# Graph convolution passes rebuilt: scaled tables, own rows added on TensorE, one scan direction

### Which function is being tuned?

```python
# block 0: three edge convolutions; block 1: four-head attention; then
def _gcn_conv(h, W, b, src, dst, norm, n):      # block 2 twice (128->64, 64->64), block 3 twice (128->128)
    h = h @ W
    msg = h[src] * norm[:, None]                # norm = dinv[src] * w * dinv[dst], self loops included
    return jax.ops.segment_sum(msg, dst, num_segments=n) + b
# block 2
x1 = relu(_gcn_conv(x, W1, b1, ...)); x2 = relu(_gcn_conv(x1, W2, b2, ...))
x = _layernorm(x + concatenate([x1, x2], axis=1))
# block 3 (w = 1)
h = relu(_gcn_conv(x, W1, b1, ...)); h = relu(_gcn_conv(h, W2, b2, ...))
x = _layernorm(x + h)
```

### What does the change do?

Rows of a group are laid out with four consecutive rows in each partition, everywhere, in place of four tiles of 128 consecutive rows; transposes therefore write or read every fourth column. Tables are stored already multiplied by the source's factor, so passes 2 and 3 gather rows that need no scaling and passes 0 and 1 scale gathered rows by the edge weight alone. Gathered and own rows are both multiplied by the identity on TensorE and accumulate in PSUM, in place of VectorE's scaling and addition. All four passes scan backward; pass 1 reads the first half of its rows from a table that pass 0 writes, in place of a second scan. The products take the scanned columns as the stationary operand, so their result is in rows; the bias comes in as a second matmul with one row, the root of the degree. ScalarE writes relu rows with the factor of each row. Attention stores a scaled copy of its rows too. The layer norm's epsilon goes into the root as a bias.

The core of the diff (in `gcn_pass` mostly the new lines; left out are the removed ones, the per-row factors and the waits for a buffer's store, and the lines that stand deep in a function are moved eight columns to the left):

```diff
 def group_rows(table, first_row, g):
-    return table[bass.ds(first_row + g * GROUP, GROUP), :].rearrange("(j p) f -> p j f", p=P)
+    return table[bass.ds(first_row + g * GROUP, GROUP), :].rearrange("(p j) f -> p j f", p=P)
...
-        t.h1, t.h2, t.x1, t.x2, t.x3, t.z1 = (dram(f"t_{n}", [2 * ROWS, D]) for n in ("h1", "h2", "x1", "x2", "x3", "z1"))
-        t.y1 = dram("t_y1", [2 * ROWS, HID2])
+        t.h1, t.h2, t.x1, t.x2s, t.x3s, t.z1s = (dram(f"t_{n}", [2 * ROWS, D]) for n in ("h1", "h2", "x1", "x2s", "x3s", "z1s"))
+        t.y1s = dram("t_y1s", [2 * ROWS, HID2])
+        t.x2, t.x3 = (dram(f"t_{n}", [GROUPS * P, GROUP]) for n in ("x2", "x3"))
+        t.u1 = dram("t_u1", [GROUPS * P, TILES * HID2])
...
-        attention_pass(nc, c, e, r, bank, t.x1, t.x2)
-        gcn_pass(nc, c, e, r, bank, 0, t.x2, e.src_at_start, False, t.y1, None, t.x3)
-        gcn_pass(nc, c, e, r, bank, 1, t.y1, e.src_at_end, True, t.x3, t.x2, None)
-        gcn_pass(nc, c, e, r, bank, 2, t.x3, e.src_at_start, False, t.z1, None, out)
-        gcn_pass(nc, c, e, r, bank, 3, t.z1, e.src_at_end, True, out, t.x3, None)
+        attention_pass(nc, c, e, r, bank, t.x1, t.x2, t.x2s)
+        gcn_pass(nc, c, e, r, t, bank, 0, t.x2s, t.y1s, None)
+        gcn_pass(nc, c, e, r, t, bank, 1, t.y1s, None, None)
+        gcn_pass(nc, c, e, r, t, bank, 2, t.x3s, t.z1s, out)
+        gcn_pass(nc, c, e, r, t, bank, 3, t.z1s, None, out)
...
-def transpose_tiles(pe, out, rows, c):
+def of_tile(j):
+    return slice(j, GROUP, TILES)
+def rows_to_columns(pe, out, rows, c):
     for j in range(TILES):
-        at = slice(j * P, (j + 1) * P)
-        last = pe.transpose(out[:, at], rows[:, at], c.ident[:, :])
+        last = pe.transpose(out[:, of_tile(j)], rows[:, j * P:(j + 1) * P], c.ident[:, :])
+    return last
+def columns_to_rows(pe, out, columns, c):
+    for j in range(TILES):
+        last = pe.transpose(out[:, j * P:(j + 1) * P], columns[:, of_tile(j)], c.ident[:, :])
     return last
...
+def gcn_pass(nc, c, e, r, t, bank, n, table, out_table, out):
...
+    flow = slice(None, None, -1)
+    entry = slice(0, 1)
+    norm_lag = 2 if final else 1
+    bias_row = (c.l2_row[0:1, 0:HID2], c.l2_row[0:1, HID2:D], c.l3_row1[0:1, :], c.l3_row2[0:1, :])[n]
+    lane_bias_row = c.l2_row[0:1, :] if weighted else c.l3_row2[0:1, :]
+    root_degree = r.rdeg2 if weighted else r.rdeg3
+    row_scale = e.y1_scale if weighted else e.z_scale
+    sum_scale = e.out2 if weighted else e.dinv3
+    residual_table = t.x2 if weighted else t.x3
...
+        b_agg, b_product = (bank[0], bank[6]), (bank[1], bank[7])
+        nb_x, nb_hid, nb_rows, nb_y1 = bank[2:6]
...
+                wait_alone(sp, S["passed"], S["product"], g - 3)
+                sp.dma_start(degree[s][:, :], root_degree[bass.ds(at(g) * GROUP, GROUP)].rearrange("(o n) -> o n", o=1))\
+                  .then_inc(S["degree_in"][s], 16)
...
+                if n == 1:
+                    sp.dma_start(tiles(both[s][:, :])[:, :, 0:HID2], partition_runs(t.u1, at(g))
+                                 .rearrange("p (j f) -> p j f", j=TILES)).then_inc(S["plain_in"][s], 16)
+                sp.dma_start(res_rows[s][:, :], partition_runs(residual_table, at(g))).then_inc(S["res_in"][s], 16)
...
+                wait_alone(sp, S["passed"], S["rows"], g + 1)
+                sp.dma_start(group_rows(out_table, 0, at(g)), by_tile(rows[s], out_wide)).then_inc(S["stored"][s], 16)
+                if weighted:
+                    wait_alone(sp, S["passed"], S["plain_rows"], g + 1)
+                    sp.dma_start(partition_runs(t.u1, at(g)), plain[s][:, :]).then_inc(S["plain_out"][s], 16)
+                wait_alone(sp, S["passed"], S["n_y1_rows"], g + 1)
+                sp.dma_start(group_rows(out_table, NODE0, g), by_tile(n_y1_rows[s], out_wide))\
+                  .then_inc(S["n_y1_out"][s], 16)
+            g = live(i, 8)
+            if g is not None and lane:
+                s = u
                 wait_alone(sp, S["passed"], S["normed"], g + 1)
+                into = group_rows(t.x3s, NODE0, g) if weighted else group_rows(out, 0, g)
+                sp.dma_start(into, tiles(n_new[s][:, :])).then_inc(S["n_out"][s], 16)
+            if g is not None and n == 1:
+                s = u
+                wait_alone(sp, S["passed"], S["normed"], g + 1)
+                sp.dma_start(partition_runs(t.x3, at(g)), rows[s][:, :]).then_inc(S["res_out"][s], 16)
+                wait_alone(sp, S["passed"], S["scaled_rows"], g + 1)
+                sp.dma_start(group_rows(t.x3s, 0, at(g)), tiles(scaled_rows[s][:, :])).then_inc(S["stored"][s], 16)
...
+                wait_alone(pool, S["passed"], S["src_scaled"] if weighted else S["turned"], g - 3)
...
             def _(pe):
         def step(i, u):
             g = live(i, 0)
+            if g is not None and lane:
+                wait_alone(pe, S["passed"], S["n_in"][u], landed(g, u, 4, 16))
+                wait_from(pe, S["n_xT"], g)
+                rows_to_columns(pe, nb_x, n_rows[u], c).then_inc(S["n_turned"], 1)
+            if g is not None:
+                s = u % 2
+                if weighted:
+                    wait_alone(pe, S["passed"], S["src_scaled"], g + 1)
+                else:
+                    wait_alone(pe, S["passed"], S["gathered"][u], landed(g, u, 4, 16 * TILES))
+                wait_alone(pe, S["passed"], S["own_in"][u], landed(g, u, 4, 16))
+                wait_from(pe, S["agg"], g - 1)
+                from_ = src_scaled[s] if weighted else src_rows[u]
                 for j in range(TILES):
+                    of = slice(j * wide, (j + 1) * wide)
+                    pe.matmul(b_agg[s][0:wide, of_tile(j)], from_[:, of], c.ident[:, :], start=True, stop=False)
+                    last = pe.matmul(b_agg[s][0:wide, of_tile(j)], own_rows[u][:, of], c.ident[:, :],
+                                     start=False, stop=True)
                 last.then_inc(S["turned"], 1)
+            if g is not None and lane:
+                s = u % 2
+                wait_alone(pe, S["passed"], S["n_xT"], g + 1)
+                wait_from(pe, S["n_y1T"], g)
+                pe.matmul(nb_hid[0:out_wide, :], c.gcn_w[n][:, :], n_xT[s][:, :], start=True, stop=True)\
+                  .then_inc(S["n_hid"], 1)
+            g = live(i, 1)
+            if g is not None:
+                s, m = (u - 1) % 2, (u - 1) % 4
+                wait_alone(pe, S["passed"], S["agg"], g + 1)
+                pe.wait_ge(S["degree_in"][m], landed(g, m, 4, 16))
+                wait_from(pe, S["plain_rows"] if n != 2 else S["rows"], g - 1)
+                if n == 0:
+                    wait_from(pe, S["rows"], g - 1)
                 for j in range(TILES):
+                    into = b_product[s][:, j * out_wide:(j + 1) * out_wide]
+                    pe.matmul(into, agg[s][0:wide, of_tile(j)], c.gcn_w[n][:, :], start=True, stop=False)
+                    last = pe.matmul(into, degree[m][0:1, of_tile(j)], bias_row, start=False, stop=True)
+                last.then_inc(S["product"], 1)
+            g = live(i, 0)
             if g is not None and lane:
                 s = u % 2
+                wait_alone(pe, S["passed"], S["n_y1T"], g + 1)
+                wait_from(pe, S["n_sum"], g)
+                if weighted:
+                    wait_from(pe, S["n_y1_rows"], g)
+                for j in range(TILES):
+                    into = nb_rows[:, j * D:(j + 1) * D]
+                    pe.matmul(into, c.ones[0:1, :], lane_bias_row, start=True, stop=False)
+                    if weighted:
+                        pe.matmul(into[:, 0:HID2], n_xT[s][:, of_tile(j)], c.gcn_w[0][:, :], start=False, stop=False)
+                        last = pe.matmul(into[:, HID2:D], n_y1T[s][0:HID2, of_tile(j)], c.gcn_w[1][:, :],
+                                         start=False, stop=True)
+                    else:
+                        last = pe.matmul(into, n_y1T[s][:, of_tile(j)], c.gcn_w[3][:, :], start=False, stop=True)
+                last.then_inc(S["n_rows_done"], 1)
+                if not weighted:
+                    wait_from(pe, S["n_y1_rows"], g)
+                    columns_to_rows(pe, nb_y1, n_y1T[s], c).then_inc(S["n_y1_turned"], 1)
+        run_steps(pe, step, 4, 12, 1)
             @block.scalar
             def _(act):
+        def apply(g, s, some):
+            into, from_ = (rows[s], res[s]) if final else (n_new[s], n_sum[s])
+            for j in some:
+                of = slice(j * D, (j + 1) * D)
+                last = act.activation(into[:, of], from_[:, of], ACT.Identity, bias=ln[s % 2].shift[:, j:j + 1],
+                                      scale=ln[s % 2].scale[:, j:j + 1])
+            return last
         def step(i, u):
             g = live(i, norm_lag + 1)
             if g is not None:
                 s = (u - norm_lag - 1) % 2
+                act.wait_ge(S["moments"], g + 1)
+                wait_from(act, S["inverse"], g - 1)
```

(169 more changed lines are left out.)

338 lines of the change are left out of this document (91 added, 247 removed).

### What does the profiler show before the change?

The page is one execution under the profiler, slowest core; times in us unless marked ns, Lnnn a source line. Parts: engine busy times, 40 slices in busy tenths (PEclk is TensorE's granted clock), DMA queues, the critical chain, the costliest instruction groups (busy, mean ns, idle before and its releaser), DMA issues. The chain is left out here.

```text
span 9400.2 us, 136648 instructions
## 1 busy us (share of the span) xinstructions
PE 7196.1 (77%) x25919; PEld 4159.1 (44%) x25919; DVE 6318.6 (67%) x17950; ACT 4521.3 (48%) x9416; POOL 5835.3 (62%) x6504
## 2 busy tenths in 40 slices
PE   4556557999989999999899999978877667753332
PEld 3445553444444444444566666643333334431111
DVE  5777772222244445666799999988888889975554
ACT  3666663444434444555444444447763347742222
POOL 5777777777744444444455555557766556657777
PEclk7666668999999999999776776769985779975555
DMA  3333434555545554555222222228865569963332
GB/s 82 96 96 101 102 97 123 145 147 147 145 142 151 152 153 139 152 153 153 72 59 61 59 61 59 62 71 216 212 174 136 135 168 253 253 174 102 101 102 81
DMA packets 1710442, 1195.09 MB, mean 127 GB/s; under 512 B 311023, under 2 KB 1535212, under 8 KB 1710316
## 3 DMA queue, kind: packets, MB, share of 16 engines
q1 hardware_dynamic: 1554780, 956.15, 35.7%
q0 software_dynamic: 150528, 236.27, 10.7%
q10 hardware_dynamic: 5008, 1.32, 0.1%
HBM read 737.93 MB, written 464.93 MB: 128 GB/s over the span
## 5 line engine op out<-in xcount | busy, mean ns | idle before, releaser
L1427 PE MATMUL bank<-ident,gcn_summed 128*128 128x128 f32 (+1 forms) x1568 | 329.6, 349 | 1102.9 <-DVE gcn_summed L1577 1102.8
L1051 POOL DMA_INDIRECT conv_src_rows<-t_h,conv_at_src x784 | 808.3, 1031 | 305.9 <-issue 190.0
L1394 POOL DMA_INDIRECT gcn_src_rows<-t_x,gcn_at_src x784 | 810.7, 1034 | 238.9 <-issue 191.5
L1527 ACT ACTIVATE gcn_y<-bank,gcn_b 64x512 f32<-64x512 f32 (+1 forms) x392 | 268.4, 685 | 1300.4 <-PE bank L1465 1300.4
L1427 PEld LDWEIGHTS bank<-ident,gcn_summed 128*128 128x128 f32 (+1 forms) x1568 | 204.9, 163 | 1424.4 <-issue 1172.7
L1188 ACT ACTIVATE conv_phi<-bank,phi_b 128x512 f32<-128x512 f32 x588 | 404.0, 687 | 654.7 <-PE bank L1126 654.7
L692 PE MATMUL bank<-wskip,node_x1T 128*128 128x128 f32 x784 | 303.8, 491 | 506.1 <-ACT node_x1T L722 506.1
L1244 DVE SCALAR_TENSOR_TENSOR conv_hT<-bank,proj_b,conv_convT 128x512 f32<-128x512 f32 x98 | 73.6, 751 | 846.3 <-ACT conv_convT L1202 846.3
L1125 PE MATMUL bank<-conv_srcT,w_src 128*128 128x512 f32 x1176 | 606.8, 598 | 5.2 <-ACT conv_srcT L1163 3.9
L1126 PE MATMUL bank<-conv_ownT,w_own 128*128 128x512 f32 x1176 | 603.9, 595 | 0.0
L1110 PE MATMUL bank<-conv_mean,psi_w 128*128 128x512 f32 x1176 | 555.1, 594 | 2.6 <-ACT conv_convT L1202 2.6
(11 more groups left out here) (317 smaller groups left out, 20379.5 us busy)
## 6 DMA issues: line engine op xcount, KB each, us to landing
conv_inv<-inv_count SPq DMA_DIRECT2D x294, 256.0 KB
t_h<-node_h_rows SPq DMA_DIRECT2D x196, 256.0 KB
t_x<-node_x_rows SPq DMA_DIRECT2D x196, 256.0 KB, 3.7
t_h<-conv_rows SPq DMA_DIRECT2D x196, 256.0 KB
gcn_own_rows<-t_x SPq DMA_DIRECT2D x196, 256.0 KB
gcn_n_rows<-t_x SPq DMA_DIRECT2D x196, 256.0 KB
gcn_res_rows<-t_x SPq DMA_DIRECT2D x196, 256.0 KB, 3.6
node_x_rows<-x SPq DMA_DIRECT2D x98, 256.0 KB
```

Of the source, the lines that this page charges most:

```text
L1051: pool.indirect_dma_start(rows_[:, j * D:(j + 1) * D], None, table[:, :], bass.IndirectOffsetOnAxis(ap=index[:, j:j + 1], axis=0))\
L1394: pool.indirect_dma_start(src_rows[s][:, j * wide:(j + 1) * wide], None, table[:, :], bass.IndirectOffsetOnAxis(ap=at_src[u8][:, j:j + 1], ...
L1427: last = pe.transpose(b_agg[0:wide, j * P:(j + 1) * P], summed[s][:, j * wide:(j + 1) * wide], c.ident[:, :])
```

### How fast was the old version?

| what | value |
|---|---|
| time, median of 3 (lowest to highest) | 9419.12 us (9405.14 to 9421.19) |
| profiled execution, its span | 9401.96 us, 9400.2 us |
| busy, TensorE / VectorE / ScalarE / GpSimd | 77% / 67% / 48% / 62% |
| mean granted TensorE clock | 0.807 |
| DMA packets, bytes | 1,710,442, 1195.09 MB |
| of them under 512 B, under 2 KB (counted up) | 311,023, 1,535,212 |

### What was predicted before the run?

In pass 2 the bound was to move from VectorE to TensorE and ScalarE; 98 groups x (1.0 + 1.4 + 0.5) saved about 285 us, less 60 for stalls, giving 9,200 us, range 9,010 to 9,400.

### Did it help?

New time over old: 1.2645, so slower.

The changed kernel takes 11905.61 us (median of 4, 11899.89 to 11908.97) against 9416.29 us before (now the median of 4): a ratio of 1.2645, interval 1.2623 to 1.2667. It is 2,489 us slower. The profiled execution spans 11905.3 us.

The account below looks back on a forecast made before the run.

Parts of the forecast that it names:

- VectorE sheds its work and stops being the bound: Pass 2 (third pass): VectorE's 6.1 busy us a group become about 4.2; the bound moves to TensorE and ScalarE.
- 6.1 less 2.72 plus 0.6: Pass 2, VectorE per group: 6.1 us busy, less scaling, sum and masking (0.68 + 0.67 + 0.69 + 0.68), plus a PSUM copy.
- TensorE goes from 20 small and three wide matmuls a group to 32 small and one wide: Pass 2: the matmul count per group before and after, used to price TensorE's work at 4.6 to 5.4 us.
- A small one takes 0.15 us and a wide one 0.51: Pass 2: matmul prices that put TensorE's work at 4.6 us a group before and 5.4 after.
- the 6.2 us forecast: Pass 2: estimated time a group, 6.7 us before, with TensorE and ScalarE handing work to and fro inside one step.
- The first two passes become 1.0 and 1.4 us a group shorter: Passes 0 and 1: from 6.8 us a group to about 5.8 and 5.4; pass 1 loses a 1.26 us scan.
- Sixty us are lost to stalls in the chain of TensorE and ScalarE: Graph passes: 60 us taken off the gain of about 285 us for stalls in the chain TensorE, ScalarE, TensorE.
- The strided operands might make every transpose slower: Strongest counter-case: strided PSUM columns and stationary reads, TensorE stalled to 7.5 us a group, about 9,560 us; slower given 0.12.
- The last pass stays near 1,050 us: Pass 3: keeps its GpSimd transfers of 1.03 us, so its time stays near 1,050 us.
- Longer runs in the transfers give little back: Stages before the passes: long runs of 512-byte packets gain little, TensorE or VectorE holding them (both near 95% in attention).

### Why was the prediction wrong?

The kernel was forecast at 9,200 us and took 11,906. The main cause is the price of a TensorE pass in the four rebuilt passes and in attention, shown by putting back one thing after another: with the rows' layout put back, so that no stationary operand is read at every fourth column, the kernel took 10,806 us (1,100 less); with the one-row bias matmuls given stationary operands of as many rows as their neighbours' on top, 9,715 us (1,091 less with the same number of passes); with those matmuls left out, 9,385 us (330 less), 0.3% below the kernel before. So two operand shapes that change no arithmetic cost about 1,100 us each in this order, and the bias matmuls as extra passes 330. The shares depend on the order: in the graph passes, reading neighbouring columns saved 900 us with the bias matmuls there and 603 without them.

- *VectorE sheds its work and stops being the bound.* Right: in the third pass (n = 2) it went from 91% busy to a quarter (407 of 1,670 us, 4.2 us a group). The forecast had 4.2 too, though its own terms (6.1 less 2.72 plus 0.6) add up to 4.0.
- *TensorE goes from 20 small and three wide matmuls a group to 32 small and one wide, each at one price.* The instructions are counted rightly; that each is one pass is wrong, and this is the first step that failed. An f32 matmul is two passes, each with its own weight load; only a transpose is one. The kernel before showed it: a wide matmul stands 118 times in a stretch of 59 groups, a set of four transposes 240 times in one of 60. Counted so, that pass goes from 26 passes a group to 58 (5,679 in 1,670 us).
- *A small one takes 0.15 us and a wide one 0.51, 4.6 to 5.4 us a group.* Wrong, and the larger error. (By these prices the sums are 4.5 and 5.3.) The 0.15 was the price of transposes of neighbouring columns with equal rows, the 0.51 that of one of the two passes of a wide matmul. At the full clock a pass cost 0.11 us with the identity, 0.24 with a stationary operand read at every fourth column, 0.18 where products and one-row biases alternate, with neighbouring columns, and 0.30 with both. At 0.11 us the 56 narrow ones of the 58 take 6.2 us alone, and with equal rows and neighbouring columns the pass took 720 us, 7.3 a group, against 685 before. So with its bias matmuls it would not have reached the 6.2 us forecast even without the two faults.
- *The clock of that pass stays at 1.00.* It was assumed without being said, and it fell to 0.60. With the layout back it was 0.77, with equal rows too 0.99, each time with TensorE busy for at least 98% of the stretch. In the first pass it fell from 1.00 to 0.50 during the one-row biases and strided products and rose again during the products with the identity. There, equal rows gave back some 470 us, of which shorter passes account for about 155; the other 315 went with the clock (0.74 to 0.96).
- *The first two passes become 1.0 and 1.4 us a group shorter, with VectorE's work gone.* Wrong even without the two faults: with the layout back and no bias matmuls they took 786 and 685 us, against 689 and 679 before. In the first, TensorE was then busy throughout (759 of 760 us). In the second no engine was busy for more than 65%, and TensorE stood waiting for VectorE's scaled rows, 212 of 500 us; busy time alone did not set its length. Why the steps of that pass do not overlap better was not tried.
- *Sixty us are lost to stalls in the chain of TensorE and ScalarE.* Not so: the profile shows no stall of TensorE in the changed kernel (1,749.2 of 1,750 us busy in the first pass); the others waited for it.
- *The strided operands might make every transpose slower, 7.5 us a group, 9,560 us in all.* The right suspect, mis-sized. (The sum holds 7.5 us in two of the three passes; in all three it would be some 9,635.) The stride cost 900 us in the graph passes and 200 in attention, where the weight loads of the strided operands rose from 0.20 to 0.33 us. It lies on the stationary read alone: transposes into every fourth PSUM column kept their load of 0.141 us, and the graph passes took the same time with and without strided PSUM writes (1,386 us either way in the first).
- *The last pass stays near 1,050 us, held by GpSimd's transfers.* Right: 1,046 us.
- *Longer runs in the transfers give little back, since TensorE and VectorE hold the stages.* Right: with the packets doubled again by the old layout (864,798 to 1,730,335) the graph passes took the same time. But attention, where the forecast saw only a little more work for ScalarE, lost 197 us: TensorE was 94% busy there already, the weight loads of its small products became strided, and it had no pause left after (1,000 of 1,000 us). With the layout put back attention took 1,757 us, 1,754 before.

The price of a one-row bias between products of 128 rows could have been read from the kernel before, in attention. There such a pair was already at work: two passes took 0.72 us from start to start at a granted clock of 0.50, where 0.43 is what two passes with the identity took at 0.50 in the changed kernel; at 1.00, products of 128 rows in a row, with results of four columns or fewer, took 0.22:

```profile
5200.48 0.80 PE L1768 MATMUL bank<-wskip,att_ownT 128*128 128x128 f32 x2
5201.20 0.79 PE L1769 MATMUL bank<-bskip_row,ones 1*128 1x128 f32 x2
...
5212.69 0.36 PE L1760 MATMUL bank<-gate_heads,att_num 128*128 128x4 f32 x2
5212.91 0.36 PE L1761 MATMUL bank<-gate_own,att_ownT 128*128 128x1 f32 x2
```

The page "SBUF — State Buffer" of the Trainium skill (section "Door 1: The DMA port swizzle") says that SBUF serves consecutive accesses within a 16-byte line at full speed and that each access that crosses to a new line is penalised. The loads here step 16 bytes from one f32 to the next, and the rise from 0.20 to 0.33 us agrees; no run with another step tests whether the line is the reason. The same passage lists a stride of four f32 as still free, and a step of exactly four was not free here. It also says that any non-contiguous access to PSUM slows matmuls significantly; the transposes into every fourth column, 0.11 us each at the full clock as with neighbouring ones, do not show that.

### What carries over to other kernels?

Count TensorE work in passes as the trace counts them, two for an f32 matmul, and price a pass by the operands it will have, not by the nearest one of another shape. Before a layout is changed to lengthen transfers, look at which stationary operands it turns into strided reads. A bias of one row in the accumulation between full matmuls was cheap here only with as many rows as its neighbours: zeros below it bought back 1,091 us. And work taken off the busiest engine shortens a pass only where the handing over between engines lets it: the second pass kept its length though VectorE fell from 88% busy to 65%.

### What did the hardware show that was not expected?

- Where a matmul pass had another number of rows than the one before, both were slower. With neighbouring columns and at the full clock, a product of 128 rows and a bias of one row took 0.36 us each (two passes), and 0.22 with the bias at 128 rows. In the lane of the first pass, products of 128 and of 64 rows in turn took 0.36 us each where products of 128 rows in a row took 0.27 (1.09 us for eight passes). That 0.27 against 0.22, all at 128 rows, shows that the number of rows is not all that sets a pass's time. What in the chip does this was not tried.
- The granted clock can fall to half while the profile shows TensorE without a pause: ten of the 17.4 us of a group in the first pass ran at 0.50. What decides it was not tried; the runs show only that it came back (0.60, 0.77, 0.99 in the third pass) as passes grew shorter.
- The matmuls with the identity that replaced VectorE's addition were not the trouble: 16 passes at 0.11 us at the full clock, 1.8 us a group, and with strides and biases gone the kernel was 0.3% faster than before.
